# A graph kernel's edge stage: one-hots from distances on ScalarE, index columns by transfers, and both tiles split in every third pair

**Profile.** One profiled execution on the slowest core, in us unless ns is written; L12 is line 12 of the kernel. 1 busy time (PEld: TensorE's weight loads), 2 busy tenths in 40 slices (PEclk: granted clock), 3 DMA queues, 4 the chain that ended last, 5 costly groups with the idle time before them and its releaser, 6 DMA issues. The chain is left out here.

```text
span 2182.3 us, 34006 instructions
## 1 busy us (share of the span) xinstructions
PE 1875.6 (86%) x8860; PEld 1256.1 (58%) x8860; DVE 1528.6 (70%) x4321; ACT 768.3 (35%) x1873; POOL 1271.8 (58%) x1508
## 2 busy tenths in 40 slices
PE   4576866665399999999999989999979999999997
PEld 2343433333155555555555557776757788788776
DVE  7987766666289989999899877777768345345333
ACT  0121111111155555555555535555553112113000
POOL 2777777777677777777777669999879000000000
PEclk7666666666699999999999989999999999999999
DMA  4111111111276666666666741111125333243232
GB/s 144 41 48 45 48 47 48 47 48 41 81 200 190 191 190 186 189 191 191 188 190 189 169 137 60 62 58 58 62 80 163 102 116 116 87 125 119 90 114 90
DMA packets 179397, 247.53 MB, mean 113 GB/s; under 512 B 28861, under 2 KB 146938, under 8 KB 179211
## 3 DMA queue, kind: packets, MB, share of 16 engines
q0 software_dynamic: 47888, 126.25, 21.1%
q1 hardware_dynamic: 99730, 93.08, 14.1%
q10 hardware_dynamic: 31592, 26.02, 3.7%
HBM read 199.08 MB, written 46.09 MB: 112 GB/s over the span
## 5 line engine op out<-in xcount | busy, mean ns | idle before, releaser
L939 POOL DMA_INDIRECT brow<-B_rows,rows x440 | 462.4, 1051 | 181.9 <-DVE pre L1042 112.5
L367 POOL DMA_INDIRECT src_list<-ring,ring_row x392 | 409.8, 1045 | 153.6 <-issue 117.1
L1826 PE MATMUL pO<-F,y 128*128 128x512 f32 x1728 | 436.3, 406 | 10.6 <-DVE y L1646 6.7
L1826 PEld LDWEIGHTS pO<-F,y 128*128 128x128 f32 x1728 | 326.5, 189 | 90.1 <-DVE y L1646 6.9
L970 PE MATMUL pEdge<-A,turned 128*128 x880 | 333.5, 490 | 0.0
L1189 POOL TENSOR_SCALAR src_oh<-iota,src_s 128x128 bf16<-128x128 bf16 x473 | 304.1, 658 | 30.3 <-PE pC L1361 28.6
L1042 DVE TENSOR_TENSOR pre<-pEdge,brow 128x1024 f32<-128x1024 f32 x220 | 268.7, 1221 | 51.3 <-PE pEdge L970 42.6
L979 PE MATMUL pNode<-hid_whole,oh 128*128 128x512 f32 x440 | 227.6, 599 | 21.4 <-DVE sums L1060 21.4
L1642 DVE CAST F<-raw 128x512 fp32r<-128x512 uint16 x432 | 173.9, 440 | 65.1 <-PE pO L1826 59.0
L792 PE MATMUL pP<-U,upto 128*128 128x182 bf16 x385 | 60.1, 322 | 159.0 <-DVE posf L555 159.0
L1004 ACT ACTIVATE turned<-pTurn 128x256 fp32r<-128x256 bf16 x220 | 84.7, 385 | 314.0 <-PE pTurn L958 314.0
(11 more groups left out here) (285 smaller groups left out, 3097.4 us busy)
## 6 DMA issues: line engine op xcount, KB each, us to landing
raw<-C_rows SPq DMA_DIRECT2D x72, 768.0 KB, 4.4
C_rows<-c_rows ACTq DMA_DIRECT2D x175, 114.5 KB, 1.7
rows<-src_list SPq DMA_DIRECT2D x110, 100.0 KB, 2.6
brow<-B_rows,rows POOLq DMA_INDIRECT x440, 3.7
B_rows<-bst SPq DMA_DIRECT2D x25, 256.0 KB, 2.1
src_list<-ring,ring_row POOLq DMA_INDIRECT x392, 2.2
hT_rows<-A SPq DMA_DIRECT2D x25, 128.0 KB, 1.8
resid<-in_x_dram SPq DMA_DIRECT2D x1, 3072.0 KB
```

The source lines that it names most:

```text
L367: nc.gpsimd.indirect_dma_start(dr.src_list[:, :, :].rearrange("p t w -> (p t) w"), bass.IndirectOffsetOnAxis(ap=ring_row[:, k % RING, t:t ...
L939: nc.gpsimd.indirect_dma_start(brow[:, t % BR, :], None, dr.B, bass.IndirectOffsetOnAxis(ap=rows_i[:, m % LCS, j, 1:2], axis=0)).then_inc( ...
L1826: last = mm(pO[m % 2][half][:, :], y[:, win, part, half * P:(half + 1) * P], F[:, n % FS, :], start=(win == 0 and part == 0), stop=False)
```

**Starting point.**

| | before |
|---|---|
| median of 3 runs | 2183.95 us |
| the profiled execution's own time | 2184.12 us |
| its span in the profile | 2182.3 us |
| PE busy over the span | 1875.6 us (86%) |
| DVE busy over the span | 1528.6 us (70%) |
| ACT busy over the span | 768.3 us (35%) |
| mean of one on DVE: L1042 (pre, 1024 columns), L1050 (hid_lower, 512 columns) | 1221 ns, 682 ns |
| 800 to 900 us, in the edge stage: PE, DVE, ACT, POOL busy | 96.97, 89.64, 57.69, 71.86 us |
| 800 to 900 us: granted TensorE clock, DMA share | 1.00, 0.66 |

**Computes.**

```python
i_idx, j_idx = edge_index[0], edge_index[1]
msg_input = concatenate([node_i, node_j, edge_features], axis=-1)   # per edge, 256 + 256 + 16
h = relu(msg_input @ mW1 + mb1)                                      # per edge, 512
messages = h @ mW2 + mb2
aggregated = segment_sum(messages, i_idx, num_segments=N)
```

**Patch.** The one-hots are no longer made by VectorE, four tiles at a time, by a comparison. ScalarE makes them in two steps per pair: the distance |source - iota| of each tile in BF16 (`distances`), and relu(1 - distance) over both tiles (`one_hots`). TensorE transposes the distances, and ScalarE turns them into one-hots as it copies them out of PSUM. The two index columns of each list row, which GpSimd copied out of the loaded rows, are now transferred from DRAM, 20 tiles at a time. In every third pair both tiles are split, so the node step has four F32R matmuls there in place of one F32 and two F32R. VectorE's `lower_part` and ScalarE's upper part then cover 1024 columns. In the first stage several semaphores are merged into one, with the same order of waits; that part of the diff is left out.

```diff
@@ -881,30 +877,32 @@
         BR = 8
         GRP = 8
         QUADS = NT // LC
-        OHQ = 4
-        WHOLE, SPLIT = 3, 2
+        CQ = 5
+        OHR = 6
+        DR = 4
+        WHOLE, SPLIT = 2, 2
         rows = g.sb("rows", [P, LCS, LC, ROW])
         rows_i = rows[:, :, :, :].rearrange("p s t w -> p (s t w)").bitcast(I32).rearrange(
             "p (s t w) -> p s t w", s=LCS, t=LC)
         rows16 = rows[:, :, :, :].rearrange("p s t w -> p (s t w)").bitcast(BF16).rearrange(
             "p (s t w) -> p s t w", s=LCS, t=LC)
         brow = g.sb("brow", [P, BR, HID])
-        oh = g.sb("oh", [P, OHQ, LC, P], F32R)
-        oh_upper = oh[:, :, :, :].rearrange("p s t k -> p (s t k)").bitcast(BF16).rearrange(
-            "p (s t k two) -> p s t k two", s=OHQ, t=LC, two=2)
+        apart = g.sb("apart", [P, DR, 2, P], BF16)
+        oh = g.sb("oh", [P, OHR, 2, P], F32R)
         turned = g.sb("turned", [P, 2, 2 * P], F32R)
         turned_e = g.sb("turned_e", [EW, 2, 2 * P], BF16)
         pre = g.sb("pre", [P, 2, 2 * HID])
         whole = g.sb("hid_whole", [P, WHOLE, HID])
-        upper = g.sb("hid_upper", [P, SPLIT, HID], F32R)
-        lower = g.sb("hid_lower", [P, SPLIT, HID], F32R)
+        upper = g.sb("hid_upper", [P, SPLIT, 2 * HID], F32R)
+        lower = g.sb("hid_lower", [P, SPLIT, 2 * HID], F32R)
         pT = [g.ps(f"pTurn{n}", [P, 2 * HID], BF16) for n in range(2)]
         pE = [g.ps(f"pEdge{n}", [P, 2 * HID]) for n in range(2)]
         pN = [g.ps(f"pNode{n}", [P, HID]) for n in range(2)]
 
-        cols_copied = g.sem("cols_copied")
+        cols_in = g.sem("cols_in")
         rows_in = [g.sem(f"rows_in{n}") for n in range(LCS)]
         b_in = [g.sem(f"b_in{n}") for n in range(BR)]
+        apart_ready = g.sem("apart_ready")
         oh_ready = g.sem("oh_ready2")
         turn_done = g.sem("turn_done")
         turn_copied = g.sem("turn_copied")
@@ -916,6 +914,22 @@
         node_done = g.sem("node_done")
         sums_ready = g.sem("sums_ready")
 
+        def both(p):
+
+            return p % 3 == 2
+
+        def first(p):
+
+            return 0 if both(p) else HID
+
+        def wholes(p):
+
+            return p - p // 3
+
+        def whole_pair(n):
+
+            return n + n // 2
+
         block = stack.enter_context(nc.Block())
 
         @block.sync
@@ -923,9 +937,13 @@
             for m in range(QUADS):
                 if m >= LCS:
                     sp.wait_ge(pre_ready, 2 * (m - LCS + 1))
-                    sp.wait_ge(cols_copied, m - LCS + 1)
                 sp.dma_start(rows[:, m % LCS, :, :], dr.src_list[:, m * LC:(m + 1) * LC, :]
                              ).then_inc(rows_in[m % LCS], 16)
+                if (m + 1) % CQ == 0:
+                    t = (m + 1 - CQ) * LC
+                    sp.dma_start(keep.cols[:, t:t + CQ * LC, :], dr.src_list[:, t:t + CQ * LC, 0:2],
+                                 allow_slow_non_contiguous=True).then_inc(cols_in, 16)
+            sp.wait_ge(cols_in, 16 * (QUADS // CQ))
 
         @block.gpsimd
         def _(pool):
@@ -933,13 +951,11 @@
                 m, j = divmod(t, LC)
                 if j == 0:
                     pool.wait_ge(rows_in[m % LCS], 16 * (m // LCS + 1))
-                    nc.gpsimd.tensor_copy(keep.cols[:, t:t + LC, :], rows[:, m % LCS, :, 0:2]).then_inc(cols_copied, 1)
                 if t >= BR:
                     pool.wait_ge(pre_ready, (t - BR) // 2 + 1)
                 nc.gpsimd.indirect_dma_start(
                     brow[:, t % BR, :], None, dr.B,
                     bass.IndirectOffsetOnAxis(ap=rows_i[:, m % LCS, j, 1:2], axis=0)).then_inc(b_in[t % BR], 16)
-            pool.wait_ge(cols_copied, QUADS)
 
         @block.tensor
         def _(pe):
@@ -948,12 +964,11 @@
 
             def turn(p):
                 q, j = divmod(2 * p, LC)
-                pe.wait_ge(oh_ready, q + 1)
+                pe.wait_ge(apart_ready, 2 * p + 2)
                 if p >= 2:
                     pe.wait_ge(turn_copied, p - 1)
                 for n in range(2):
-                    nc.tensor.transpose(pT[p % 2][:, n * P:(n + 1) * P], oh_upper[:, q % OHQ, j + n, :, 1],
-                                        keep.ident16[:, :])
+                    nc.tensor.transpose(pT[p % 2][:, n * P:(n + 1) * P], apart[:, p % DR, n, :], keep.ident16[:, :])
                 for n in range(2):
                     last = nc.tensor.transpose(pT[p % 2][0:EW, (2 + n) * P:(3 + n) * P],
                                                rows16[:, q % LCS, j + n, 4:4 + EW], keep.ident16[:, :])
@@ -972,16 +987,23 @@
                 last.then_inc(edge_done, 1)
 
             def node(p):
-                q, j = divmod(2 * p, LC)
+                to = pN[p % 2][:, :]
+                pe.wait_ge(oh_ready, p + 1)
                 if p >= 2:
                     pe.wait_ge(sums_ready, p)
-                pe.wait_ge(whole_ready, p + 1)
-                mm(pN[p % 2][:, :], oh[:, q % OHQ, j, :].bitcast(F32), whole[:, p % WHOLE, :], start=True, stop=False)
+                if not both(p):
+                    pe.wait_ge(whole_ready, wholes(p) + 1)
+                    mm(to, oh[:, p % OHR, 0, :].bitcast(F32), whole[:, wholes(p) % WHOLE, :], start=True, stop=False)
                 pe.wait_ge(upper_ready, p + 1)
-                mm(pN[p % 2][:, :], oh[:, q % OHQ, j + 1, :], upper[:, p % SPLIT, :], start=False, stop=False)
+                tiles = (0, 1) if both(p) else (1,)
+                for n in tiles:
+                    mm(to, oh[:, p % OHR, n, :], upper[:, p % SPLIT, n * HID:(n + 1) * HID],
+                       start=(both(p) and n == 0), stop=False)
                 pe.wait_ge(lower_ready, p + 1)
-                mm(pN[p % 2][:, :], oh[:, q % OHQ, j + 1, :], lower[:, p % SPLIT, :], start=False, stop=True
-                   ).then_inc(node_done, 1)
+                for n in tiles:
+                    last = mm(to, oh[:, p % OHR, n, :], lower[:, p % SPLIT, n * HID:(n + 1) * HID], start=False,
+                              stop=(n == 1))
+                last.then_inc(node_done, 1)
 
             pe.wait_ge(sums_ready, 1)
             for i in range(PAIRS + 3):
@@ -996,25 +1018,54 @@
 
         @block.scalar
         def _(act):
+            def distances(p):
+                q, j = divmod(2 * p, LC)
+                act.wait_ge(rows_in[q % LCS], 16 * (q // LCS + 1))
+                if p >= DR:
+                    act.wait_ge(turn_done, p - DR + 1)
+                    act.wait_ge(oh_ready, p - DR + 1)
+                for n in range(2):
+                    nc.scalar.activation(apart[:, p % DR, n, :], keep.iota[:, :], ACT.Abs,
+                                         bias=rows[:, q % LCS, j + n, 0:1], scale=-1.0).then_inc(apart_ready, 1)
+
+            def one_hots(p):
+                act.wait_ge(apart_ready, 2 * p + 2)
+                if p >= OHR:
+                    act.wait_ge(node_done, p - OHR + 1)
+                nc.scalar.activation(oh[:, p % OHR, :, :], apart[:, p % DR, :, :], ACT.Relu, bias=keep.ones[:, 0:1],
+                                     scale=-1.0).then_inc(oh_ready, 1)
+
+            def turn_over(p):
+                act.wait_ge(turn_done, p + 1)
+                if p >= 2:
+                    act.wait_ge(edge_done, p - 1)
+                nc.scalar.activation(turned[:, p % 2, :], pT[p % 2][:, 0:2 * P], ACT.Relu, bias=keep.ones[:, 0:1],
+                                     scale=-1.0, accum_out=keep.pair_deg[:, p:p + 1])
+                nc.scalar.copy(turned_e[:, p % 2, :], pT[p % 2][0:EW, 2 * P:4 * P]).then_inc(turn_copied, 1)
+
+            def relus(p):
+                act.wait_ge(pre_ready, p + 1)
+                if not both(p):
+                    if wholes(p) >= WHOLE:
+                        act.wait_ge(node_done, whole_pair(wholes(p) - WHOLE) + 1)
+                    nc.scalar.activation(whole[:, wholes(p) % WHOLE, :], pre[:, p % 2, 0:HID], ACT.Relu
+                                         ).then_inc(whole_ready, 1)
+                if p >= SPLIT:
+                    act.wait_ge(node_done, p - SPLIT + 1)
+                nc.scalar.activation(upper[:, p % SPLIT, first(p):2 * HID], pre[:, p % 2, first(p):2 * HID], ACT.Relu
+                                     ).then_inc(upper_ready, 1)
+
+            for p in range(2):
+                distances(p)
             for i in range(PAIRS + 2):
                 if i < PAIRS:
-                    act.wait_ge(turn_done, i + 1)
-                    if i >= 2:
-                        act.wait_ge(edge_done, i - 1)
-                    nc.scalar.activation(turned[:, i % 2, :], pT[i % 2][:, 0:2 * P], ACT.Copy,
-                                         accum_out=keep.pair_deg[:, i:i + 1])
-                    nc.scalar.copy(turned_e[:, i % 2, :], pT[i % 2][0:EW, 2 * P:4 * P]).then_inc(turn_copied, 1)
-                p = i - 2
-                if p >= 0:
-                    act.wait_ge(pre_ready, p + 1)
-                    if p >= WHOLE:
```

(68 more changed lines are left out.)

**Forecast.** The prediction took VectorE's chain, as long as TensorE's 2.93 us per pair, to bound the edge stage: three pairs 8.92 us against 8.79, 9 us slower over 220, part perhaps won back; predicted 2190 us, range 2166 to 2216.

**Effect.** New time over old: 1.0073, so slower.

The changed kernel is slower: 2201.44 us (median of 9 runs, 2198.05 to 2202.88) against 2184.98 us (10 runs of the kernel before). The ratio is 1.0073, 95% interval 1.0063 to 1.0083. The profiled execution took 2198.84 us, its span 2197.0 us.

The account below looks back on a forecast made before the run.

Parts of the forecast that it names:

- The long lower part delays the sums in a third pair (one with both tiles split) and eats what TensorE saves there: VectorE's chain in the edge stage: 1024 columns, not 512, take about 0.54 us more; TensorE's work falls 0.36 per three pairs.
- The slack: VectorE's chain beside TensorE: perhaps 0.05 us spare of 2.93, the next node step starting 0.20 us after the sums.
- Splitting costs 9 us: Edge stage: three pairs take 8.92 us against 8.79, 0.04 per pair, 9 us slower over 220 pairs.
- TensorE streams without a gap in the kernel before, 2.93 us a pair, 220 times: Edge stage before the change: each pair of tiles takes 2.93 us, read from 802.96 to 805.89 us.
- ScalarE's added work just fits into its idle time: Edge stage: two distances and a one-hot, at most 1.16 us per pair, against 1.28 us idle on ScalarE.
- One activation costs at most what a 256-column copy costs, 0.385 us: ScalarE: each distance or one-hot bounded by the 256-column turn's mean, so 3 x 0.385 = 1.16 us per pair.
- The column transfers load the DMA engines by a fifth of the stage, at 37 ns a packet: 56,320 packets of 8 bytes, about 130 us on 16 engines, on a 0.66 share; mostly hidden, row loads queue behind.
- slower was forecast: Whole kernel: slower had chance 0.45, against 0.30 for within 0.2% and 0.25 for faster.

**Why the time came out as it did.**

The main cause of the slowdown is the place of ScalarE's new work. The distances and one-hots stand ahead of its hidden parts in each round, so the upper part comes about a microsecond later (1.77 us after the start of the copy of the turned rows, 0.79 us before); VectorE makes the lower part from it and only then adds the sums, and TensorE's next node step waits for these sums. With the hidden parts put first and nothing else changed, the kernel took 2167.1 us in place of 2201.4: this order costs 34 us by the medians, 31 us by the ratios to the kernel before that ran beside each (0.9931 and 1.0073). The price hangs on VectorE's order too: with only the sums moved ahead of the lower part, and ScalarE as in the changed kernel, it took 2139.6 us and TensorE had 0.7 us of stalls in place of 54.0. Two other effects were in the same diff. A line that loads 8 pair places into VectorE's registers, not 9, is worth 18 to 20 us: alone on the kernel before it gave 2165.5 us against 2183.6, ratio 0.9909. The split of both tiles in every third pair is worth about nothing or costs a little: the changed kernel without it took 2196.9 us, ratio 1.007, and the kernel before with it alone 2191.3 us against 2182.0. In ratios of 2184 us: the register load alone -20 us; from there to the changed kernel with ScalarE's hidden parts first, 0.9909 to 0.9931, +5 us for the split, the one-hots on ScalarE and the transfers together, which is at the edge of the noise (each ratio is known to 4 us); ScalarE's order +31 us; in all +16 us, as measured.

Point by point:

- *The long lower part delays the sums in a third pair (one with both tiles split) and eats what TensorE saves there.* Right, and close in size. The forecast was a stall of 0.54 - 0.05 = 0.49 us against 0.36 us saved. With ScalarE's delay taken away it was 0.38 us against 0.32 saved (a node step of 1.33 us became 1.01). The slack was undersized: the node step can start 0.10 us after the sums end, not 0.20. With the sums put before the lower part, all stalls together were 0.7 us and the kernel took 2139.6 us.
- *Splitting costs 9 us.* Added alone to the kernel before it did cost 9.3 us; within the changed kernel it cost 0.7 to 4.5 us.
- *TensorE streams without a gap in the kernel before, 2.93 us a pair, 220 times.* Wrong. One pair in eight had a node step 0.8 us late or more, 22.8 us in all, because VectorE stood idle for 0.9 us at a register load before the sums. The window read for the prediction, 803 to 806 us, lay between two such stalls, and the page had the sign: 23.6 us of idle time put down to "issue" before the sums. So the one line of the diff that took it away was passed over, a gain of 18 us by the medians.
- *ScalarE's added work just fits into its idle time.* This step failed, and it is the dearest, 31 to 34 us. The amount was nearly right: two distances and the one-hots took 0.70 + 0.50 = 1.20 us per pair against 1.16 forecast. ScalarE's busy time per 100 us rose from 57.7 to 90.7 us, and it still had idle time. But a total that fits says nothing of the order. The copy of the turned rows and the first hidden part started 0.26 us apart before and 1.25 us after. VectorE's wait for the upper part, none before, was 12.9 us between 700 and 900 us.
- *One activation costs at most what a 256-column copy costs, 0.385 us.* Too low: a distance over 128 columns took 0.399 us and the one-hots over 256 columns 0.500 us. The copy of the turned rows itself, now with a bias read from a [128,1] operand, took 476 ns in place of 385. The Trainium skill, page "ScalarE: Activation LUTs", section "What ACT_TABLE_LOAD costs", says that a bias read from a [128,1] operand adds about 93 ns to an ACTIVATE, whose time is then 280 ns plus 0.833 ns per element. That gives an estimate of 387 ns for 128 columns and 493 ns for 256, and this trace agrees (399 and 500 ns, and 91 ns more for the copy).
- *The column transfers load the DMA engines by a fifth of the stage, at 37 ns a packet.* The direction was right, the size was not: the queue's share went from 5.5% to 9.9% of 16 engines, 4.4 points, or about 9 ns a packet. They did no harm: with all of them in place and the sums put first, TensorE had 0.7 us of stalls.

The time of 2201.4 us lies in the range, and slower was forecast, but the forecast of 2190 came near by two misses that partly cancelled, over 30 us too little on ScalarE and 18 us of gain not seen at the register load. That it came near is luck.

**What to carry to other kernels.**

When work moves to an idle engine, count not only whether it fits but what it now stands in front of: here the same operations in another order were worth over 30 us, and a swap of two steps of different pairs on the engine behind it about 60 us. Follow the loop from a buffer's release to its next use over every engine, and put first on each what the busiest engine waits for next. Before calling an engine gapless, look at a stretch longer than any period in the code (here 8 pairs), and read idle time put down to "issue" as a cost that a line of code owns.

**What the runs showed of the hardware.**

- Loading nine values into VectorE's registers left 0.88 to 1.24 us of idle time before the next operation in the kernel before; loading eight left none that shows. The difference was 18.1 us over 28 loads in the kernel before, some 40 us in the kernel after, where the sums began 2.33 us after the lower part ahead of the load and not 1.57. Whether it is the number, or the value that was in use and loaded again, wasn't tried.
- The column transfers, 48,640 packets of 8 bytes between 600 and 1200 us, raised the queue's share by 4.4 points of 16 x 600 us, 422 us, about 9 ns per packet. The packets of the same queue in the kernel before, most of them row loads of 800 bytes, took 37 ns in the mean.
- A ScalarE distance over 128 columns, with its bias read per partition, took 0.399 us, more than a copy over 256 columns without one (0.385 us); two such distances started and ended within 0.70 us.
